# Low-rank stage of a four-block transformer kernel: four 512-column products per group into a PSUM bank that nothing reads

**Profiler page.** One profiled execution on the slowest core, in us unless ns is written; L12 is line 12 of the kernel. 1 busy time (PEld: TensorE's weight loads), 2 busy tenths in 40 slices (PEclk: granted clock), 3 DMA queues, 4 the chain that ended last, 5 costly groups with the idle time before them and its releaser, 6 DMA issues. The chain is left out here.

```text
span 3452.6 us, 95073 instructions
## 1 busy us (share of the span) xinstructions
PE 3039.5 (88%) x34096; PEld 2055.4 (60%) x34128; DVE 2674.7 (77%) x5823; ACT 1624.8 (47%) x2545; POOL 895.3 (26%) x940
## 2 busy tenths in 40 slices
PE   4999668998999979998799938898889888888889
PEld 2666555665666646666566626666655465656655
DVE  5887776886777757776588859999986599899965
ACT  2665214654333335553356625555553355555533
POOL 1000000000000000000100036666652266666634
PEclk9999668998999989999899969999999999999999
DMA  4111001110000011110011110000001100000022
GB/s 141 30 29 22 0 3 29 29 29 10 1 0 0 0 29 41 40 38 2 16 27 29 28 58 11 8 7 9 6 4 32 23 11 8 11 8 11 2 70 76
DMA packets 193348, 80.30 MB, mean 23 GB/s; under 512 B 179155, under 2 KB 182149, under 8 KB 192517
## 3 DMA queue, kind: packets, MB, share of 16 engines
q1 hardware_dynamic: 191876, 73.38, 9.1%
q0 software_dynamic: 1280, 4.20, 0.3%
HBM read 35.71 MB, written 8.39 MB: 13 GB/s over the span
## 5 line engine op out<-in xcount | busy, mean ns | idle before, releaser
L768 ACT ACTIVATE probs_t<-ps_pt 128x1024 f32<-128x1024 f32 x256 | 262.2, 1024 | 385.5 <-PE ps_pt L882 385.5
L630 DVE TENSOR_REDUCE row_max<-ps_s 128x16 f32<-128x1024 f32 x256 | 313.1, 1223 | 135.4 <-PE ps_s L871 132.4
L1970 POOL TENSOR_TENSOR kblk<-kblk 128x1024 f32<-128x1024 f32 x128 | 301.5, 2356 | 191.1 <-DVE kblk L2011 191.1
L635 DVE TENSOR_TENSOR probs<-ps_s,row_max 128x1024 f32<-128x1024 f32 x256 | 311.9, 1218 | 11.7
L614 POOL TENSOR_TENSOR x<-x,out_bias_L 128x512 f32 (+1 forms) x32 | 40.7, 1271 | 1028.4 <-DVE x_norm L424 519.8
L904 PE MATMUL ps_o<-v,probs_t 128*64 128x18 f32 x8192 | 285.1, 212 | 5.4 <-issue 5.2
L904 PEld LDWEIGHTS ps_o<-v,probs_t 128*64 128x64 f32 x8192 | 259.7, 138 | 40.3 <-issue 18.8
L882 PE MATMUL ps_pt<-ident,probs 128*128 128x128 f32 x2048 | 277.1, 278 | 3.1 <-ACT probs L763 3.1
L871 PE MATMUL ps_s<-kblk,q_t 64*64 64x512 f32 x2048 | 271.7, 603 | 7.0 <-issue 7.0
L763 ACT ACTIVATE probs<-probs 128x1024 f32<-128x1024 f32 x256 | 269.7, 1053 | 15.6 <-DVE probs L635 14.1
L1988 POOL TENSOR_TENSOR kblk<-kblk,small_d 128x1024 f32<-128x1024 f32 x128 | 243.6, 1903 | 50.6 <-POOL small_d L1980 50.6
(11 more groups left out here) (305 smaller groups left out, 6879.2 us busy)
## 6 DMA issues: line engine op xcount, KB each, us to landing
ci<-in_ctx_t SPq DMA_DIRECT2D x64, 256.0 KB, 3.0
kblk<-k_t SPq DMA_DIRECT2D x768, 16.0 KB
ci<-x SPq DMA_DIRECT2D x64, 128.0 KB
ci<-x SPq DMA_DIRECT2D x128, 63.0 KB
x<-in_x_in SPq DMA_DIRECT2D x4, 1024.0 KB, 8.1
mask<-in_mask_l SPq DMA_DIRECT2D x64, 64.0 KB, 2.5
kblk<-ci SPq DMA_DIRECT2D x256, 16.0 KB
out<-x SPq DMA_DIRECT2D x1, 4096.0 KB, 11.1
```

Source lines behind the costliest of these rows:

```text
L630: dve.tensor_reduce(row_max[u % 2][:, :], scores_of(u), AX, ALU.max).then_inc(max_ready.sem, 1)
L635: dve.tensor_tensor(probs[u % 2][:, :, :], scores_of(u), row_max[u % 2][:, :].unsqueeze(2).broadcast_to([P, HEADS, S]), ALU.subtract).then ...
L768: act.activation(probs_t[:, :, :], ps_pt[:, :, :].rearrange("p a (r t) -> p (a r) t", t=P), ACT.Copy).then_inc(pt_ready.sem, 1)
L1970: pool.tensor_tensor(a, a, b_, ALU.add).then_inc(rotated.sem, 1)
```

**Starting point.**

- median of 3 runs: 3454.64 us (3454.24 to 3457.28)
- the profiled execution: 3454.24 us, span 3452.6 us
- PE busy: 3039.5 us (88%)
- DVE busy: 2674.7 us (77%)
- ACT busy: 1624.8 us (47%)
- mean granted TensorE clock: 0.951

**Task.**

```python
base = x @ W.T
proj = l2norm(x @ Wp.T + bp); simn = l2norm(sim, axis=0)
lw   = softmax(proj @ simn * exp(min(temp, CLAMP_MAX)))     # 4 experts
ret  = where(arange(4) == argmax(lw), lw, 0)
l_i  = (x @ Wd_i.T) @ Wu_i.T                                # ranks 1, 2, 4, 8
return base + sum_i ret_i * l_i
```

**Patch.** PE gets four more matmuls per group, f32, 128 x 128 weights (`ident`) and 512 columns of `w_1`, an array of weights that has been loaded by then. They wait for nothing and nothing waits for them. Three stand between the base product and the wait for the gates, one behind the up projection.

```diff
+                    def keep_busy(times):
+                        for _ in range(times):
+                            pe.matmul(ps_scores[0][:, 0, :], ident[:, :],
+                                      w_1[:, 0:GTOK // INTER, :].rearrange("p e i -> p (e i)"), start=True, stop=True)
+
                     def body(g, par, ahead, ahead2):
                         base(g, par)
+                        keep_busy(3)
                         up(g)
+                        keep_busy(1)
                         if ahead2:
                             turn_and_route(g + 2, par)
```

**Effect.** The kernel now needs 0.68% more time.

The changed kernel takes 3479.53 us (median of 4 runs, 3477.37 to 3480.3) against 3455.56 us (4 runs) of the kernel before: ratio 1.0068, 95% interval 1.0051 to 1.0086. It is 24 us slower.

A forecast was written before the change was run, and what follows sets the result against it. The prediction took DVE, not PE, to bound the low-rank stage. Middle groups 25 us, first and last some 5, half clock 5 to 8, less 2 or 3 given back, made about +33 us: 3487 us, range 3472 to 3508.

The forecast's parts named there:

- The step that the wait for the gates doesn't bind: Low-rank stage, PE: gates are finished before the addition the base product awaits, so three products delay the turned gates.
- The step of the slack: ACT's Exp to DVE: three products take 2.7 us, 0.72 us is slack, 2.0 us lands on DVE: 10.6 us a group.
- The term for the middle groups: Low-rank stage: 10.6 us a group at full clock against 8.90 us, 1.7 x 15 = 25 us more.
- The term for the first and last group: First and last group of the low-rank stage, where nothing overlaps: some 5 us more.
- The mis-sized term: Start of the low-rank stage at half clock: one or two groups of about 15 us add 5 to 8 us.
- The step that the products hold the clock up: PE in the low-rank stage: the products should hold the clock up, with PE some 80% busy.
- The 2 or 3 us that the next attention was to give back: Start of the next attention: a higher clock may give back 2 or 3 us.
- The step that PE's half clock is free before the change: Low-rank stage before the change: base and up products are already done when DVE wants them, despite PE's half clock.
- The rival, 3447 us: Copy's delay absorbed, clock 2.4 GHz, every group 8.6 us, next attention starts fast: 3447 us; chance of faster 0.03.

**Why the prediction held, and which of its terms were off.**

The measured outcome: 24 us slower (3479.5 against 3455.6 us, ratio 1.0051 to 1.0086). The forecast was 3487 us, 3472 to 3508.

**The main cause.** ACT works in program order: it copies the turned gates of one group and only then takes Ln and Exp for the next, and DVE's chain needs that Exp. Three products between the base product and the turning of the gates delay the copy, and DVE's wait for Exp grew from 6.1 to 27.9 us over the stage; the last group, which nothing overlaps, adds 2.0 us. Moving Ln and Exp ahead of the copy, with all four products in place, gave 3452.5 us; moving all four products behind the up projection, with ACT as it was, gave 3456.0 us. Either takes the whole loss away, so it is the order and not PE's load. The Trainium skill, page "PSUM — Partial Sum Buffer", section "Engine vs sequencer instructions", says that the queues of ScalarE, VectorE and GpSimdE are strictly first in, first out; the trace agrees: in one group of the changed kernel the input of the Ln was ready at 393.74 us, and the Ln started only at 395.79 us, behind the start of the late copy at 395.30 us.

**The step that the wait for the gates doesn't bind, so that the products aren't hidden in it: right.** PE turns the gates as soon as the products are through.

**The step of the slack, the time by which Exp was done ahead of its use (2.7 us of products, 0.72 us of slack, 10.6 us a group at full clock): right to within 0.2 us.** Measured are 10.4 to 10.5 us. With two products ahead of the gates and two behind the up projection it was 9.5 to 9.6 us where the clock held, one product of 0.86 us less.

**The term for the middle groups, 1.7 x 15 = 25 us: 19.1 us.** The first 14 intervals took 127.0 us before and 147.8 us after, 20.7 us more, of which 1.6 us belong to a dip of the clock (below). The average of 8.90 us that the forecast went by had the short last interval in it (6.48 us); the fourteen others are 9.07 us. So the added time was 10.44 - 9.07 = 1.37 us and not 1.7 us a group, and there are fourteen such intervals and not fifteen.

**The term for the first and last group, some 5 us: 3.8 us** (first addition 1.8 us later, last interval 2.0 us longer).

**The mis-sized term: one or two groups at half clock, 5 to 8 us more. It was 1.6 us.** The clock rose during the first group's products (0.50 in the 12 us before 370 us, 0.87 in the 10 us after), so no group ran at half clock to its end; what the start cost is inside the 1.8 us above. One dip, around 444 to 449 us, made one interval 12.1 instead of 10.5 us. The 15 us that the forecast gave a group at half clock was never reached: the longest interval of any run, with three products ahead and none behind, was 13.5 us.

**The step that the products hold the clock up: right (0.66 before, 0.98 after, from 370 to 500 us), but closer than the forecast had it.** PE was busy for 75% of that time, not some 80% (97.2 of 130 us). With the one product behind the up projection left out, the clock was 0.85 and the kernel took 3502.9 us. The reason given, PE's busy share, doesn't sort the runs: with two products ahead and two behind PE was busy for 82% (106.1 us) and the clock was 0.94. So it is partly luck that this step came out right.

**The 2 or 3 us that the next attention was to give back: none.** Its key projection starts 7.34 us behind the last addition, at half clock (2.07 us for one product), in both. So 25 + 5 + 6.5 - 2.5, put at 33 us, came out as 19.1 + 3.8 + 1.6 = 24.5 us in the traces, 24.0 us in the medians.

**The step that PE's half clock is free before the change, as its products are done when DVE wants them: nearly, not quite.** Seven groups waited 6.1 us in total for Exp. With Ln and Exp moved ahead of the copy in the kernel before, 2.9 us of that are left, 2.3 of them ahead of the first addition, so about 3 us were the price of the half clock.

**The rival, 3447 us, if the delay was absorbed and every group took 8.6 us: the first half can be had, not the second.** With the delay absorbed (all four products in place, Ln and Exp ahead of the copy) and the clock at 1.00 from 370 to 500 us, the intervals were 8.6 and 9.1 us by turns, and so they were at 0.67 with the same order on ACT and no products. The 9.1 us that the trace of before shows beside an 8.6 aren't the half clock's doing. So a full clock had no more to give here than the some 3 us above, and 3452 us is what absorbing the delay brings.

**What to carry to other kernels.**

Work that only fills an engine isn't free because that engine has time left: follow what the next instruction on it releases, and what stands behind that in the *other* engine's program. Here the filler delayed a copy that nobody was in a hurry for, and the copy blocked an Exp that the bounding engine needed; the same four products behind the up projection cost some 2 us, which the runs don't tell from nothing, and the same filler in place cost nothing once the Exp stood ahead of the copy.

Before buying clock, ask whether the bounding engine would notice. With Ln and Exp ahead of the copy, so that its operands came on time, DVE took the same 8.6 and 9.1 us a group with TensorE at 0.67 and at 1.00 of full speed.

**What the runs showed of the hardware that wasn't expected.**

- One product of 0.86 us per group was worth 23 us through the clock. With three ahead of the gates and one behind the up projection, the granted clock of 370 to 500 us was 0.98; without the one behind, 0.85, and the clock fell nearly once per group. What decides between the two stays open. PE's longest idle time in a group, ahead of the base product, was 1.8 to 2.0 us without the one behind and 1.2 to 1.4 us with it, but that doesn't sort the runs: with two ahead and two behind, the same work in all, PE was idle for no more than 0.8 us at a time inside the loop, and the clock was 0.94, with five falls. The Trainium skill, page "TensorE: Matmul & The Clock Gate", section "What's actually happening", says that the default state is throttled and activity releases the throttle; the first group agrees: the clock went from 0.50 to 1.00 within the three added products (4.32 us for six records, against 2.74 at full clock), while in the kernel before it was still 0.50 from 370 to 380 us.
- The alternation of 8.6 and 9.1 us follows the two groups of the loop's body, not the clock. In the longer one the trace has an idle time of some 0.4 us ahead of the first operation of `choose`, put down to issue; that it is the turn of the loop is a guess. In the changed kernel it doesn't show (10.39 and 10.48 us), as the wait for Exp comes later and swallows it.
